# Selection bursts that wait and signal per slot, a new order of all steps, and zero products ahead of the last post products

## The chip, the cores and the metric

The kernel runs on one core of a Trainium2 chip. The metric is the device time of one execution in microseconds (us). Engines are named as the profile names them: PE is TensorE (PEld its weight loads), DVE is VectorE, ACT is ScalarE, POOL is GpSimd, SP is SyncE. Every engine works through its own list of instructions in order, and they meet only at semaphores.

## The reference

32 graphs of 256 nodes with 64 features each, with a dense 0/1 adjacency (about one pair in eight joined). Two layers, each followed by a residual sum and a layer norm without gain:

1. A PNA layer. With `h_mod[n, m] = x[n] W_a + x[m] W_b + b`, every node n takes, over its neighbours m, the mean, the maximum, the minimum and the standard deviation. The four are concatenated, also times `log(deg+1)/4.86` and times `4.86/log(deg+1)`, joined with x, and multiplied by `W_post` ("the post products").
2. A gated layer: two linear layers with relu, a sum over the neighbours through the adjacency ("message"), then a GRU cell whose gates come from message and state.

Mean and standard deviation are matrix products with the adjacency. The maximum and the minimum over neighbours are not, and they are the bulk of the work.

## The kernel before

**How maximum and minimum are made.** The 256 nodes are cut into 52 groups of 5. For each graph and each group, a table of 32 columns holds the maximum over each of the 32 subsets of the group's five value vectors (`TABLE`, four doublings on DVE; 128 rows: 64 features for the maximum, and 64 negated for the minimum). Transposed tables (`TP`, PE, copied out by ACT) stand on 32 partitions per group, four groups to a tile, 13 tiles to a graph. Which subset of a group is present among a node's neighbours is a one-hot of 32 rows per node (`M`: match products on PE in bf16, then a relu on ACT). A *selection* multiplies the two: one product of 32 rows by 256 columns in f32 picks, for every node, the subset's maximum. Four such products, one to each 32-row strip of PE's array, cover a tile.

**Slots, bursts, folds.** The results lie in `main_ps`, six PSUM banks, in three slots of two banks each (`main_slot`: slot number modulo 3). A slot holds 1024 f32 columns: two groups of each of two tiles. A graph has 13 slots. The first one is copied to `ext` by ACT (step `FIRST`, semaphore `taken`); the other twelve are folded into `ext` by DVE with a running maximum (step `FOLD`, semaphore `folded`). PE fills slots in *bursts* (`SELECT`, function `select_tiles`, L666): one burst d of a pair of graphs takes two tiles, eight products, sixteen PE instructions, and fills slots 2d and 2d+1. In a burst whose two tiles are of one graph, products u = 0, 1 of both tiles go to the first slot and u = 2, 3 of both to the second. Burst 6 has the last tile of one graph and the first of the next; there a drain of PE stands between its halves. Before its first product a burst waits until the old contents of both slots are folded or taken; after its last product it signals once (`selected`), and folds and copies wait for that.

**Everything else.** All other PE results go through the two banks of `pool_ps`, step by step in turn; each step may start when ACT has emptied the step two before it (`filled`, `emptied`). `V` makes the values, `SQ` the neighbour sums, `STAT` (POOL) and `STD` (ACT, a square root) the mean and the deviation, `MST` their transpose, `U` the post products of one graph (twelve PE instructions), then `AMP`, `ATT`, `YPART`, `YH`, `SQH`, `VARH`, `ROOTH`, `H` the first norm, `HT`, `M1`, `M2`, `MSG`, `GA`, `GB` the second layer, `NEW` its tanh, and `MINUS` to `OUT` the end of it.

**What sets the order.** Work is done in 16 pairs of graphs. Each step has three written numbers: for a middle pair, for the first pair and for the last. `in_order` sorts all steps of all pairs by 40 x pair + number, and each engine walks through its own part of the list. So steps of several pairs interleave, and an engine's order is nothing but these numbers. In the last pair the late steps of POOL run on DVE. `idle_products(n)` issues n bf16 products of zeros of 512 columns; eleven stand at the start and, in the last pair, some before `HT` (30), `M1`, `M2`, `MSG` (7) and `GB`.

**The start.** SP and ACT load the first weights and inputs; PE's first real step waits for `first_in` (four loads) and `v_pre` (DVE's constants, the last of them a negation of `wc_pm` that itself waits for all four loads).

The lines that matter: L605 zero products, L666 selection products, L657 match, L645 table transpose, L625 `MST`, L704 to L706 post products, L713 `HT`, L767 and L768 gates, L1052 fold, L854 `STD`, L841 ACT's plain copies, L936 and L937 gates out.

## Time and profile before

| what | us |
|---|---|
| three runs: lowest, median, highest | 660.83, 662.48, 664.80 |
| the profiled execution, its own time | 660.98 |
| its span, first to last instruction | 659.2 |
| busy: PE, DVE | 599.4 (91%), 595.9 (90%) |
| busy: ACT, POOL | 484.7 (74%), 371.2 (56%) |
| mean granted TensorE clock | 0.987 of full |

Busy is the share of the span in which an engine has an instruction in work. PE's products are pipelined, so that a busy PE need not be at its peak. In a row of the timeline the first number is the start from the beginning of the span, the second the time that the row's instructions cover, and the bracket gives the idle time just before and what ended it. A group that runs on without a pause is merged into one row.

### The profile page before, as it was taken

How to read it: one execution, taken by the hardware profiler on the slowest of the kernel's cores; microseconds unless marked ns; L12 is line 12 of the kernel's file. 1: busy time of each engine (PE TensorE's matmuls, PEld its weight loads, DVE VectorE, ACT ScalarE, POOL GpSimd, SP SyncE). 2: the span in 40 equal slices, each digit the busy share in tenths (PEclk: the TensorE clock that was granted, in tenths of full speed). 3: DMA queues.
4: the chain of work that ended last, by engine and by line, in shares of the span. 5: the costliest groups of instructions: out<-in, count | busy, mean ns of one | idle time of the engine just before them, and what ended most of it. 6: DMA issues, size and time to landing. Idle time of an engine off the chain costs nothing.

```text
span 659.2 us, 16419 instructions
## 1 busy us (share of the span) xinstructions
PE 599.4 (91%) x5723; PEld 413.3 (63%) x5725; DVE 595.9 (90%) x696; ACT 484.7 (74%) x981; POOL 371.2 (56%) x671
## 2 busy tenths in 40 slices
PE   7888999999999999999999999999999999998782
PEld 4565666666666666666666666666666766665551
DVE  4999999999999999999999999999999999998933
ACT  3674677778787878878887777878787787876522
POOL 3741548455565756657484665647476565657522
PEclk8999999999999999999999999999999999999987
DMA  3200001010000101010010101001010100000000
GB/s 100 74 6 19 20 5 38 5 37 5 22 18 5 46 6 45 5 29 20 5 46 5 45 7 45 5 7 41 5 46 5 29 30 6 10 1 9 1 17 17
DMA packets 22844, 14.64 MB, mean 22 GB/s; under 512 B 12266, under 2 KB 22636, under 8 KB 22764
## 3 DMA queue, kind: packets, MB, share of 16 engines
q1 hardware_dynamic: 22602, 13.56, 7.3%
q8 instruction: 48, 0.79, 0.5%
q14 instruction: 32, 0.26, 0.1%
q10 hardware_dynamic: 162, 0.03, 0.0%
HBM read 11.49 MB, written 2.10 MB: 21 GB/s over the span
## 4 chain that ended last, share of the span: by engine, by line
PE 63%; DVE 18%; issue 9%; POOL 6%; ACT 4%; POOLq 0%; DVEq 0%; ACTq 0%
PE main_ps L666 27%; DVE ext L1052 14%; PE pool_ps L657 6%; PE pool_ps L767 4%; PE pool_ps L645 4%; PE pool_ps L704 3%; PE pool_ps L706 3%; PE pool_ps L705 3%; PE main_ps L605 2%; PE pool_ps L633 2%; PE pool_ps L635 2%; PE pool_ps L750 2%; PE pool_ps L616 2%; DVE ext_h L1072 1%; PE pool_ps L725 1%
## 5 line engine op out<-in xcount | busy, mean ns | idle before, releaser
L1052 DVE TENSOR_TENSOR ext<-main_ps,ext 128x1024 f32<-128x1024 f32 x384 | 469.5, 1223 | 32.9 <-PE main_ps L666 18.3
L666 PE MATMUL main_ps<-onehot,tab_t 32*128 32x256 f32 x3328 | 243.8, 403 | 24.4 <-DVE ext L1052 20.3
L666 PEld LDWEIGHTS main_ps<-onehot,tab_t 32*128 32x128 f32 x3328 | 149.5, 184 | 85.3 <-DVE ext L1052 56.3
L890 ACT ACTIVATE onehot<-pool_ps,mbias 128x512 f32<-128x512 f32 (+1 forms) x224 | 144.3, 653 | 34.5 <-PE pool_ps L657 32.7
L657 PE MATMUL pool_ps<-adjt_all,match 128*128 128x256 bf16 x448 | 85.5, 277 | 10.7 <-ACT u_p L906 6.0
L841 ACT ACTIVATE tab_t<-pool_ps 128x512 f32<-128x512 f32 (+1 forms) x128 | 64.2, 513 | 29.3 <-PE pool_ps L645 27.7
L1064 DVE TENSOR_TENSOR table<-table,c_val 128x104 f32<-128x104 f32 (+3 forms) x128 | 76.7, 600 | 4.9 <-ACT c_val L841 4.6
L645 PE MATMUL pool_ps<-ident,table 128*128 128x128 f32 x416 | 71.5, 286 | 3.6 <-DVE table L1064 1.3
L657 PEld LDWEIGHTS pool_ps<-adjt_all,match 128*128 128x128 bf16 x448 | 31.3, 97 | 59.2 <-ACT onehot L890 15.2
L645 PEld LDWEIGHTS pool_ps<-ident,table 128*128 128x128 f32 x416 | 47.1, 141 | 27.0 <-ACT onehot L890 8.9
L489 POOL TENSOR_TENSOR r_h<-n_parts,rz 128x256 f32<-128x256 f32 x15 | 10.9, 726 | 79.4 <-ACT n_parts L937 79.4
L841 ACT ACTIVATE ext<-main_ps 128x1024 f32<-128x1024 f32 x32 | 32.8, 1025 | 9.7 <-PE main_ps L666 9.7
L767 PE MATMUL pool_ps<-w_gru,mh 128*128 128x256 f32 x128 | 38.0, 393 | 1.1 <-ACT mh L928 0.9
L854 ACT ACT_TABLE_LOAD x30 | 38.5, 1283 | 0.5
L616 PE MATMUL pool_ps<-c_sq,adj_f 128*128 128x129 f32 x256 | 36.2, 285 | 0.3 <-ACT tab_t L841 0.2
L1268 POOL TENSOR_TENSOR adjt_all<-adj_f,zero 128x512 bf16<-128x512 f32 x32 | 33.2, 1038 | 4.7 <-DVE wc_pm L1205 4.7
L704 PE MATMUL pool_ps<-w_ext,ext_r 128*128 128x192 f32 x128 | 33.8, 346 | 2.3 <-DVE ext_r L1078 2.1
L616 PEld LDWEIGHTS pool_ps<-c_sq,adj_f 128*128 128x128 f32 x256 | 31.8, 195 | 5.7 <-issue 3.6
L1275 POOL TENSOR_SCALAR log_c<-log_deg 128x4 f32<-128x4 f32 x16 | 3.8, 235 | 51.2 <-ACT log_deg L945 51.2
L906 ACT ACTIVATE u_p<-pool_ps 128x384 f32<-128x384 f32 x32 | 15.7, 490 | 22.1 <-PE pool_ps L706 21.5
L705 PE MATMUL pool_ps<-w_ms,ms_t 128*128 128x192 f32 x128 | 31.9, 332 | 0.0
L706 PE MATMUL pool_ps<-w_x,x_t 65*128 65x192 f32 x128 | 31.9, 330 | 0.0
(152 smaller groups left out, 961.8 us busy)
## 6 DMA issues: line engine op xcount, KB each, us to landing
adj_f<-in_adj_tr SPq DMA_DIRECT2D x32, 256.0 KB, 2.9
x_t<-in_x_tr SPq DMA_DIRECT2D x32, 64.0 KB, 2.1
out<-y_out SPq DMA_DIRECT2D x32, 64.0 KB, 2.2
match<-in_match SPq DMA_DIRECT2D x1, 448.0 KB, 3.9
w_ext<-in_w_post SPq DMA_DIRECT2D x2, 48.0 KB
w_ms<-in_w_post SPq DMA_DIRECT2D x2, 48.0 KB
ident<-in_ident SPq DMA_DIRECT2D x1, 64.0 KB, 4.1
w_s<-in_w SPq DMA_DIRECT2D x4, 16.0 KB, 1.9
```

Of the source, the lines that this page charges most:

```text
L616: i = pe.matmul(pool_ps[:, c + nh * N:c + nh * N + 2 * D + 1], adj_fp[:, half, r], c_sq[b][:, half, :], start=(half == 0), stop=(half == H ...
L645: i = pe.transpose(pool_ps[:, c + (t - t0) * P:c + (t - t0 + 1) * P], table[b][:, GT * t:GT * (t + 1), :].rearrange("p g c -> p (g c)"), i ...
L657: last = pe.matmul(pool_ps[:, c + (t % 2) * N:c + (t % 2 + 1) * N], match[:, i, :], adj_of(q, b)[:, half, :], start=(n == 0), stop=(n == l ...
L666: return pe.matmul(main_ps[:, at:at + N], tab_t[b][rows, i * P:(i + 1) * P], onehot[i // 2][rows, t * N:(t + 1) * N], start=True, stop=True)
L704: pe.matmul(o, ext_r[:, r], w_ext[:], start=True, stop=False)
L705: pe.matmul(o, ms_t[b][:, r], w_ms[:], start=False, stop=False)
L706: i = pe.matmul(o, of_pair(x_t, q, b)[:, r], w_x[:], start=False, stop=True)
L767: pe.matmul(o, mh[:, b * N + nh * P:b * N + (nh + 1) * P], w_gru[b][:], start=True, stop=False)
L841: return act.activation(o, i, ACT.Copy)
L890: act.activation(onehot[d][:, 0:n], pool_ps[:, c:c + n], ACT.Relu, bias=mbias[:]).then_inc(emptied, 1)
L1052: dve.tensor_tensor(ext[b][:], main_ps[:, c:c + 2 * BANK], ext[b][:], ALU.max).then_inc(folded, 1)
L1064: dve.tensor_tensor(table[b][:, :, n:2 * n], table[b][:, :, 0:n], v, ALU.max).then_inc(tabled, 1)
```

## The change

1. **Waits per slot.** `select_tiles` no longer waits for both slots before its first product. It waits for the first slot's old contents (`free(s0 - 2)`), does u = 0, 1 of its first tile, and waits for the second slot (`free(s0 - 1)`) ahead of u = 2.
2. **Signals per slot.** In a burst of one graph `selected` is raised by one after u = 1 of the second tile (first slot done) and by one after u = 3 (second slot done). Burst 6 raises it by two at its end. Folds and `FIRST` wait for their own slot, `TP` and `M` copies for the whole burst.
3. **Order.** All numbers of all steps are new.
4. **The last pair.** Eight zero products also stand before its post products of the second graph (`U`, 1); all zero products write to another bank, and in the last pair they wait until all folds but two are done. ACT does a sigmoid of a dummy column just before the last pair's `GA`.
5. **The start.** The load of `wc_pm` has its own semaphore `values_in`; ACT issues its three loads without waiting for DVE's first constants.

```diff
-IDLE_BEFORE = {'HT': 30, 'M1': 2, 'M2': 2, 'MSG': 7, 'GB': 2}
+IDLE_BEFORE = {("U", 1): 8, ("HT", 0): 30, ("M1", 0): 2, ("M2", 0): 2, ("MSG", 0): 7, ("GB", 0): 2}
...
-def burst_of(s):
-    return s // 2
+def burst_through(s):
+    return s - s % 2 + 2
+def slot_through(s):
+    return burst_through(s) if s % (2 * SLOTS) in (SLOTS - 1, SLOTS) else s + 1
...
-                if some(n := folds_before(s0 - 1)):
-                    pe.wait_ge(folded, n)
-                if some(n := s0 - 1 - folds_before(s0 - 1)):
-                    pe.wait_ge(taken, n)
+                def free(n):
+                    if some(f := folds_before(n)):
+                        pe.wait_ge(folded, f)
+                    if some(n - folds_before(n)):
+                        pe.wait_ge(taken, n - folds_before(n))
...
+                free(s0 - 2)
                 if b0 == b1:
                     for b, i in pair_of:
                         for u in range(GT):
+                            if i == i0 and u == 2:
+                                free(s0 - 1)
                             last = one_group(b, i, u, slots[u // 2] + u % 2 * BANK + i % 2 * N)
+                            if i == i1 and u % 2:
+                                last.then_inc(selected, 1)
                 else:
                     for u in range(GT):
                         b, i = pair_of[u // 2]
+                        if u == 2:
+                            free(s0 - 1)
                         one_group(b, i, u, slots[u // 2] + u % 2 * BANK)
                     pe.drain()
...
-                last.then_inc(selected, 1)
+                    last.then_inc(selected, 2)
...
-                    if q.j == NPAIR - 1 and name in IDLE_BEFORE:
-                        idle_products(IDLE_BEFORE[name])
+                    if q.j == NPAIR - 1 and (name, b) in IDLE_BEFORE:
+                        pe.wait_ge(folded, folds_before(2 * SLOTS * NPAIR - 2))
+                        idle_products(IDLE_BEFORE[name, b])
...
             def gates_out(q, k, c, t0):
+                if q.j == NPAIR - 1 and t0 == 0:
+                    act.activation(blank[:, 1:2], blank[:, 0:1], ACT.Sigmoid)
...
-            act.wait_ge(v_pre, 1)
-            act.dma_start(w_tok[D:D + 1, D:2 * D], row(b_pre)).then_inc(first_in, 16)
             act.dma_start(w_tok[0:D, 0:D], w_pre[D:2 * D, :]).then_inc(first_in, 16)
             act.dma_start(w_tok[0:D, D:2 * D], w_pre[0:D, :]).then_inc(first_in, 16)
+            act.dma_start(w_tok[D:D + 1, D:2 * D], row(b_pre)).then_inc(first_in, 16)
+            act.wait_ge(v_pre, 1)
...
-            dve.wait_ge(first_in, FIRST)
+            dve.wait_ge(values_in, 16)
```

Sorting the new numbers as `in_order` does gives, for a middle pair j (a bracket is the offset of the pair to which the step belongs):

```
PE before  SELECT3 TP1.0 SQ1 M1.2 | SELECT4 MST0 TP1.1 TP0.3 | SELECT5 TP1.3 V0[+1] M1.1 | SELECT6 SQ0[+1] M1.3 |
           SELECT7 TP1.2 M0.0[+1] | SELECT8 HT[-1] V1[+1] M1[-1] | SELECT9 M1.4 U0 MST1 M0.2[+1] M1.5 | SELECT10
PE after   SELECT3 TP1.0 SQ1 M1.2 | SELECT4 MST0 TP0.3 TP1.3 M1.1 | SELECT5 TP1.1 V0[+1] | SELECT6 SQ0[+1] M1.3 |
           SELECT7 MST1 TP1.2 M0.0[+1] | SELECT8 HT[-1] V1[+1] M1[-1] | SELECT9 M1.4 U0 M1.5 M0.2[+1] | SELECT10
ACT before TP0.3 NEW TP1.3 V0[+1] SQH M1.1 FIRST1 SQ0[+1] M1.3 STD1 TP1.2 M0.0[+1] ... LOG M1.4 U0 MST1
ACT after  TP0.3 SQH TP1.3 M1.1 NEW TP1.1 V0[+1] STD1 FIRST1 SQ0[+1] M1.3 MST1 TP1.2 M0.0[+1] ... M1.4 LOG U0
DVE        TABLE1.1 to TABLE1.3 move from among the second graph's folds to behind them and among the next
           pair's first folds; VARH moves ahead of FOLD0.12; the rest of DVE's list is nearly the same.
```

The other bursts of a middle pair keep what stands between them. In the first pair the new PE list begins `W_TURN V0 V1 M0.0` (before: `V0 W_TURN M0.0`, `V1` after `TP0.0`), and `W_GRU` moves into the second pair. In the last pair `SQ1` moves from between `SELECT1` and `SELECT2` to behind `SELECT2`, and `MSG`, `GA`, `GB` of the pair before, which stood behind `SELECT7` and `SELECT8`, stand behind `SELECT8`, `SELECT9` and `SELECT10`. DVE has `CENTRE` between `FOLD0.12` and `FOLD1.1` there, where it had nothing. SP's loads stand in another order, each still pairs ahead of its use.

## Rows read from the trace of the kernel before

**Rows 1.** Busy time by stage (us from the span's start), and two groups of instructions

```profile
54.00:584.00 530.00, 500.93 (x4928) 349.31 (x4927) 503.61 (x554) 419.13 (x842) 315.98 (x574) 1.00 0.07 21
584.00:627.00 43.00, 35.51 (x351) 23.82 (x350) 38.85 (x40) 26.51 (x52) 22.75 (x39) 1.00 0.03 7
...
L1052 DVE TENSOR_TENSOR ext<-main_ps,ext 128x1024 f32<-128x1024 f32 x384 | 469.5, 1223 | 32.9 <-PE main_ps L666 18.3
L666 PE MATMUL main_ps<-onehot,tab_t 32*128 32x256 f32 x3328 | 243.8, 403 | 24.4 <-DVE ext L1052 20.3
```

**Rows 2.** Timeline of DVE in a middle pair: folds with idle time before them

```profile
333.99 5.04 DVE L1052 TENSOR_TENSOR ext<-main_ps,ext 128x1024 f32<-128x1024 f32 x4 [0.32 <-PE main_ps L666]
...
339.50 1.22 DVE L1052 TENSOR_TENSOR ext<-main_ps,ext 128x1024 f32<-128x1024 f32 x1 [0.29 <-PE main_ps L666]
```

**Rows 3.** Timeline of PE in the same pair: bursts 4 to 8, and some neighbours

```profile
332.70 1.15 PE L666 MATMUL main_ps<-onehot,tab_t 32*128 32x256 f32 x16
...
335.27 1.15 PE L666 MATMUL main_ps<-onehot,tab_t 32*128 32x256 f32 x16 [0.25 <-DVE ext L1052]
...
337.83 1.54 PE L666 MATMUL main_ps<-onehot,tab_t 32*128 32x256 f32 x16
...
340.78 1.15 PE L666 MATMUL main_ps<-onehot,tab_t 32*128 32x256 f32 x16
...
343.34 1.15 PE L666 MATMUL main_ps<-onehot,tab_t 32*128 32x256 f32 x16 [0.61 <-DVE ext L1052]
...
347.60 0.49 PE L704 MATMUL pool_ps<-w_ext,ext_r 128*128 128x192 f32 x2
...
349.56 0.38 PE L625 MATMUL pool_ps<-ident,m_s 128*128 128x128 f32 x2
350.38 0.67 PE L657 MATMUL pool_ps<-adjt_all,match 128*128 128x256 bf16 x4 [0.44 <-ACT u_p L906]
```

**Rows 4.** Timeline of ACT there: NEW's table load, V0's first copy, SQH, FIRST1, STD1's table load

```profile
335.53 1.28 ACT L958 ACT_TABLE_LOAD   x1
...
337.64 0.26 ACT L841 ACTIVATE table<-pool_ps 128x52 f32<-128x52 f32 x1 [0.23 <-PE pool_ps L635]
...
338.49 0.45 ACT L951 ACTIVATE squares_h<-y_h 128x256 f32<-128x256 f32 x1
...
339.49 1.02 ACT L841 ACTIVATE ext<-main_ps 128x1024 f32<-128x1024 f32 x1
...
341.59 1.28 ACT L854 ACT_TABLE_LOAD   x1
```

**Rows 5.** Timeline of DVE in the last pair: the fold behind burst 7

```profile
610.02 1.22 DVE L1052 TENSOR_TENSOR ext<-main_ps,ext 128x1024 f32<-128x1024 f32 x1 [1.34 <-PE main_ps L666]
```

**Rows 6.** The tail: busy time and clock of the last post products, then the timeline

```profile
628.10:631.90 3.80, 3.73 (x12) 3.70 (x14) 0.67 (x2) 0.42 (x1) 0.72 (x1) 0.55 0.02 4
...
632.09 6.42 PE L605 MATMUL main_ps<-idle 128*128 128x512 bf16 x29
...
637.17 0.43 DVE L465 TENSOR_TENSOR h<-y_h,stats_h 128x256 f32<-128x256 f32 x1 [1.74 <-POOL stats_h L1285]
...
638.35 0.38 PE L713 MATMUL pool_ps<-ident,h 128*128 128x128 f32 x2
...
646.40 1.28 ACT L936 ACT_TABLE_LOAD   x1 [1.20 <-PE pool_ps L768]
...
647.54 0.27 PE L768 MATMUL pool_ps<-b_parts,ones_p 128*128 128x256 bf16 x1
...
648.24 0.39 ACT L936 ACTIVATE rz<-pool_ps 128x256 f32<-128x256 f32 x1
```

**Rows 7.** Timeline of the start: values, first weight transpose (PE), second graph's first table (DVE)

```profile
5.96 1.20 PE L633 MATMUL pool_ps<-x_t,wc_pm 65*128 65x256 f32 x2
...
8.00 0.25 PE L774 MATMUL pool_ps<-ident,w_tok 65*64 65x65 f32 x1 [0.39 <-DMA ident<-in_ident]
...
14.10 0.88 DVE L1064 TENSOR_TENSOR table<-table,c_val 128x104 f32<-128x104 f32 x1 [2.24 <-ACT c_val L841]
```

In the rows of stages the columns are: start and end, length, then busy time (and instructions) of PE, PEld, DVE, ACT and POOL, the granted clock as a share of full, the share of the DMA engines, and GB/s.

102 lines of the change are left out of this document (51 added, 51 removed), and 40 rows, old and new, of tables (GPSIMD_STEPS, POOL_STEPS).

## The prediction, made before the changed kernel was run

> **What bounds the kernel now.** First the busy times by stage [rows 1]: in the 530 us of the middle fourteen pairs DVE is busy for 503.6 and PE for 500.9, both about 95%. Neither is the bound alone. The group of folds says the rest: 384 folds of 1223 ns are 469.5 us, the largest block, and 32.9 us of idle time stand before them, of which 18.3 are put down to PE. The selection products have 20.3 us of idle time put down to the folds. The two wait for each other in turns, and that ring is what the change touches.
>
> The timelines of one middle pair show how it turns [rows 2, 3]. Take burst 4: it starts at 332.70, takes 1.15 (sixteen instructions of 403 ns each in the mean [rows 1], so they run side by side), ends at 333.85, and the fold of its first slot starts at 333.99, after 0.32 us of idle: 0.14 from the end of a burst to the fold. That fold ends at 333.99 + 1.22 = 335.21, and burst 5, which needs its slot, starts at 335.27: 0.06 from a fold to a burst. So a turn in which both wait costs 0.06 + 1.15 + 0.14 = 1.35 from one fold's end to the next slot, while DVE has one fold (1.22 and some 0.03 to hand over) to do: it stands still for about 0.1, counted from hand-over to hand-over some 0.05. The folds with more idle before them (0.32, 0.29) lie behind bursts that PE reached late or that are long: burst 4 comes directly behind other PE work, and burst 6 has the drain and takes 1.54 instead of 1.15.
>
> PE's own idle time is as telling. In the pair it stands still for 0.25 before burst 5, 0.61 before burst 8 and 0.44 ahead of M0.2, where it waits for ACT to empty the post products [rows 3]. Elsewhere one product follows the other: burst 6 starts 2.56 and burst 7 5.51 after burst 5, both directly behind other PE work. The ring is therefore a path that is mostly PE's, with a fold in it where PE waits.
>
> **Waits per slot.** Where PE waits for the second slot, u = 0, 1 of the first tile are now done before. What is left is u = 2, 3 of the first tile and all of the second. The last two strips of the array still have two tiles each to do after the wait, as before, so the burst ends no earlier and PE leaves it at the same time. The first slot is ready earlier, since its last two products no longer share the strips' time with what went before them: by at most half of the burst, 0.58, and at least 0; I take 0.4. That is more than the 0.05 that DVE loses in a plain turn, so those losses go, about five a pair, 0.25 us of idle. But a turn starts only when PE is there. In bursts that PE reaches late (4, 6, 7 here) both slots are free at the start, and the first signal comes with the last group of products, almost at the old time. And because the path is PE's there, DVE's gain of 0.05 elsewhere is waited away at the next late burst. I put the gain of steady pairs from this part at 0.
>
> What the extra wait costs where it is already met: the post products from 347.60 and the transpose at 349.56 stand twelve times 0.163 apart, although that transpose waits for three semaphores first [rows 3]. So a wait that is met opens no gap: 0. The other end is the drain, 1.54 - 1.15 = 0.39 a burst. I take 0, the nearer row, since a drain waits for results and a met wait does not. Waits for `taken` hang only on FIRST, which comes once in thirteen slots. Behind the blocked u = 2 in PE's list stand the rest of the burst and all later steps; they stood behind the same fold before, so nobody waits longer. SP's and POOL's queues are not touched.
>
> The signals: one more increment in twelve of thirteen bursts. No row shows a burst with two; the bounds are 0 and one hand-over of 0.14. I take 0, as the first increment now falls inside the burst. The Trainium skill, page "TensorE: Matmul & The Clock Gate", section "The cost: per-tile semaphore tail", says that increments of products on several tiles are done one after the other, about 26 ns each. By that the sum would be at most 16 x 12 x 0.026 = 5 us worse, an estimate, if all lay on the path.
>
> **The order in a middle pair.** PE's transpose MST1 goes from behind U0 to behind burst 7. There PE stood still for 0.61 [rows 3], so it fits. It leaves the full stretch between bursts 9 and 10: its 0.38, some 0.28 of it not under its neighbours. But M0.2 waits for ACT to empty U0 either way (0.44), and in ACT's new list the log, with a table load of the kind of the 1.28 loads in [rows 4], stands behind M1.4 and directly ahead of U0, so that U0 comes out 0.1 to 0.2 later. Gain 0.1, at most 0.28.
>
> Against it: ACT's new list has STD1 ahead of FIRST1. From the end of M1.1's copy, which I estimate at 0.8 after burst 5's start, come NEW (a table load of 1.28 and a tanh), TP1.1's copy, V0's five copies (338.49 - 337.64 = 0.85), STD1 (1.28 and a root) and FIRST1 (1.02) [rows 4]. The three short ones cost about as much as SQH's 0.45 each: 1.28 + 0.45 + 0.45 + 0.85 + 1.28 + 0.45 + 1.02 = 5.8, thus FIRST1 ends 6.6 to 6.7 after burst 5's start. Before, it ended at 339.49 + 1.02 = 340.51, that is 5.24 after. The first fold of the second graph starts one burst and one hand-over behind burst 7: 5.51 + 1.15 + 0.14 = 6.80. So FIRST1 is just in time. But SQ0's copy, on which the moved MST1 waits, then comes at 6.9 to 7.0 instead of directly behind the old FIRST1, MST1 and TP1.2 and M0.0 follow hand over hand with ACT, and burst 8 starts about 8.4 after burst 5 instead of 343.34 - 335.27 = 8.07: a loss of 0.2 to 0.3. VARH ahead of FOLD0.12 takes that fold's 0.29 of idle, but the same 6.80 for PE follows. TABLE1.1 to 1.3 move from a stretch where PE is late to another one: 0.
>
> Together 0 a pair, between -0.28 and +0.4. Over fourteen pairs: 0, from -3.9 to +5.6.
>
> **The last pair.** From 584 to 627 DVE is busy for 38.85 of 43.0, 90% [rows 1]; at the middle's 95% it would be done 2.0 earlier. The new list takes SQ1 away from bursts 1 to 2 and spreads MSG, GA, GB over bursts whose folds leave PE time. And behind burst 7 DVE stands still for 1.34 [rows 5]: CENTRE now fills 0.4 of it, and the slot is ready 0.4 earlier, as PE waits there. I take 0.45 for this place and 0.85 for the rest: -1.3, between 0 and -3.3.
>
> **The tail.** The clock falls to its lower level (1.2 GHz) where PE has waited for the last folds: the last post products take 3.80 with a granted clock of 0.55 of full [rows 6]; at the full clock they take 349.56 - 347.60 = 1.96 [rows 3]. Eight zero products directly behind the first graph's post products, at 6.42/29 = 0.22 each, fill 1.8 of the wait; they are over before the last fold's results are, so they delay nothing. Then the post products end 3.80 - 1.96 = 1.8 earlier. The 30 zero products behind them ran until 632.09 + 6.42 = 638.51, and HT at 638.35, although H was ready at 637.60; both chains move by the same 1.8, so HT comes 1.75 earlier. Bounds: 0 if the clock falls all the same, 2.5 if the zero products end before H. At the gates the table load of 646.40 goes ahead of its wait. The second gates' sigmoid stood at 648.24; its products end at 647.54 + 0.27 = 647.81, then 0.09: 647.90. Gain 0.35, not 1.28, since PE is next late. Tail: -2.1.
>
> **The start.** W_TURN now stands first, and it waits for `ident`, which landed for the product at 8.00 [rows 7]. So the values, which started at 5.96, come at 8.2: +2.2, whatever the three loads of ACT and `values_in` save. For it V1 follows at once, so DVE no longer waits 2.24 before the second graph's first table at 14.10, and four tables are done before the first fold. I take -1.0, between -2.7 and +2.2.
>
> **The sum.** -1.0 + 0 - 1.3 - 2.1 = -4.4. The profiled execution took 660.98, with 1.8 outside its span that stay: 656.6. The median of the runs is 1.5 above it, so 662.48 - 4.4 = 658.1. Faster by 0.66%. About 0.5% (3.3 us) is what a measurement can tell from no change: 659.2 to 665.8 is "same".
>
> **The rivals.**
> (a) MST1 is free and ACT keeps up: the path loses the full 0.28 a pair, 654.2. For it: the 0.61 of idle. Against: U0's wait.
> (b) The ring dissolves: all 18.3 us of the folds' idle time due to PE go; with the tail's 2.1, 642. Against: PE is 95% busy and most of the waits lie behind bursts that it reaches late.
> (c) ACT falls behind at STD1 and FIRST1, 0.4 a pair: 658.1 + 5.6 = 663.7, near no change.
> (d) The start gains nothing and loses its 2.2: 661.3.
> (e) The other side, slower than before: the wait between u = 1 and u = 2 splits the group of products that ran on four strips at once, also where it is met. At half of the drain's 0.39, in nine bursts a pair that PE reaches without a pause, this is 0.2 x 9 x 14 = 25 us, for PE has nothing to give there: 683. It decides from 0.04 a burst on, where it eats the 4.4. Against: the met wait at 349.56.
> (f) The two increments are done one after the other ahead of the fold's start: one hand-over of 0.14 before eight folds a pair is 15.7 us: 673.8. It is the skill's rule above, and the nearest row for its size is the 0.14.
>
> **Chances.** Forecast 0.48 (its own range 654.5 to 662, of which a quarter is "same"), (a) 0.17, (b) 0.05, (c) 0.15, (d) 0.05, (e) 0.07, (f) 0.03. Faster: 0.35 + 0.16 + 0.05 = 0.56. Slower: (e), (f) and the worse part of (c), 0.14. The rest, 0.30, is the same. The range 650 to 666 leaves out (b), (e), (f) and little more.
>
> **What would show it.** The fold's idle behind plain bursts (5, 8, 11) falls from some 0.05 to the bare hand-over, and that of burst 4 stays. Bursts of one graph still take 1.15 where PE finds both slots free; 1.3 or more is (e). The pair's period stays at 37.7 within 0.3; burst 8 starts 8.3 to 8.5 behind burst 5; at 8.1 with burst 10 earlier it is (a). The last post products take 2.0 at full clock, else the tail's 1.8 is wrong. No table load follows the last gates. The first values start at 8.2. The forecast is wrong as a whole if the period moves by over 0.4.

## The result, and the profile after

| kernel | median, us | lowest to highest | ratio to the kernel before, with its 95% interval |
|---|---|---|---|
| before | 661.89 | 660.83 to 664.80 | 1 |
| changed | 658.22 | 657.40 to 659.05 | 0.9943 (0.9918 to 0.9968) |

The change makes the kernel faster by 3.7 us, 0.57%. The prediction said 658.1 and 0.66%. The total is right by luck. The whole gain was predicted for the start, the last pair and the tail (-4.4 together) and nothing for the split waits and signals. The runs show the reverse: the split alone brings 4.9 us in the old order (e2), and everything else in the change, without the split, makes the kernel slower by 2.1 (e8). The experiments below take the two apart.

The page of the changed kernel, the two groups that face [rows 1] (busy time, mean ns of one | idle time before them, and what ended most of it):

```profile
L1075 DVE TENSOR_TENSOR ext<-main_ps,ext 128x1024 f32<-128x1024 f32 x384 | 469.1, 1222 | 33.6 <-PE main_ps L674 19.2
L674 PE MATMUL main_ps<-onehot,tab_t 32*128 32x256 f32 x3328 | 254.6, 403 | 4.5 <-ACT tab_t L861 1.5
```

The selection's idle time is gone from PE's side (24.4 us in [rows 1], 4.5 here), but its busy time grew by 10.8, and the folds wait as long as before (32.9, now 33.6). PE enters a burst while the second slot is still in use, and then stands inside it. That part of the wait now counts as busy. So the fallen idle number is no measure of a gain here; only starts and ends can tell.

Busy time by stage of the changed kernel (columns as in [rows 1]):

```profile
54.00:584.00 530.00, 502.49 (x4922) 354.54 (x4916) 503.71 (x553) 418.02 (x844) 317.81 (x573) 1.00 0.07 20
584.00:627.00 43.00, 39.05 (x364) 25.90 (x360) 38.57 (x42) 27.78 (x53) 23.56 (x40) 1.00 0.03 7
627.40:629.40 2.00, 2.00 (x12) 1.97 (x13) 0.18 (x1) 0.80 (x2) 1.56 (x3) 1.00 0.03 8
```

In the middle DVE and PE are as busy as before. The last row is the last post products: twelve instructions in 2.0 us at the full clock, where [rows 6] has 3.80 at 0.55.

Timeline of PE in the middle pair of [rows 3], the changed kernel, bursts 4 to 8:

```profile
332.66 1.15 PE L674 MATMUL main_ps<-onehot,tab_t 32*128 32x256 f32 x16
...
335.15 1.18 PE L674 MATMUL main_ps<-onehot,tab_t 32*128 32x256 f32 x16
337.72 1.54 PE L674 MATMUL main_ps<-onehot,tab_t 32*128 32x256 f32 x16
340.61 1.40 PE L674 MATMUL main_ps<-onehot,tab_t 32*128 32x256 f32 x16
342.05 0.44 PE L633 MATMUL pool_ps<-ident,m_s 128*128 128x128 f32 x2
343.44 1.15 PE L674 MATMUL main_ps<-onehot,tab_t 32*128 32x256 f32 x16
```

Bursts that find both slots free still take 1.15. Burst 5 has no idle time before it any more, and burst 7 takes 1.40, because it waits inside. Burst 8 starts 343.44 - 335.15 = 8.29 after burst 5; it was 8.07.

To see where time goes, I cut each execution at the same five marks, read from the PE and DVE timelines: the start of burst 5 in pairs 1, 5 and 14 (the first is pair 0), the end of the last fold, and the end of the span. All of the following kernels are told below; of e9, e11 and e12 it is enough here that they keep the old order and have the edits of the tail.

| stretch, us | before | changed | e2 split alone | e5 waits alone | e6 signals alone | e8 new order, joined | e3 m_r early | e9 | e11 | e12 tail alone |
|---|---|---|---|---|---|---|---|---|---|---|
| to burst 5 of pair 1 | 69.16 | 67.86 | 68.77 | 71.23 | 70.34 | 69.69 | 68.56 | 68.36 | 68.30 | 69.25 |
| pairs 1 to 5 | 152.59 | 153.84 | 151.68 | 152.25 | 152.14 | 154.35 | 151.22 | 151.60 | 151.65 | 152.61 |
| pairs 5 to 14 | 340.44 | 339.73 | 338.24 | 340.06 | 339.26 | 340.85 | 339.79 | 337.95 | 338.34 | 340.44 |
| pair 14 to the last fold | 64.50 | 64.36 | 64.27 | 65.31 | 65.80 | 67.60 | 64.43 | 64.71 | 64.25 | 65.87 |
| tail | 32.51 | 30.31 | 32.44 | 31.34 | 30.83 | 30.21 | 30.30 | 32.58 | 30.76 | 31.13 |
| span | 659.2 | 656.1 | 655.4 | 660.2 | 658.4 | 662.7 | 654.3 | 655.2 | 653.3 | 659.3 |

Each column is one execution, and the ends of a kernel vary more from one to the next than its middle. The changed kernel and e4 have the same instructions in the first row and take 67.86 and 68.99; e9 and e11, which differ by the place of one wait, part by 1.8 in the tail.

Changed minus before: -1.30 + 1.25 - 0.71 - 0.14 - 2.20 = -3.10. The prediction had -1.0, 0 (for the two middle stretches), -1.3 and -2.1. Set against e2, which has the split and nothing else, the changed kernel wins 0.9 at the start and 2.1 in the tail and loses 3.7 between them.

**Where the start's gain went.** Between pairs 1 and 5 the changed kernel loses 1.25. PE stands still there for POOL. POOL in pair 2 of the changed kernel, from the attenuation step on:

```profile
120.86 1.03 POOL L1300 TENSOR_TENSOR att<-log_c,m_ones 128x4 f32<-128x4 f32 x1
121.86 1.04 POOL L1291 TENSOR_TENSOR adjt_all<-adj_f,zero 128x512 bf16<-128x512 f32 x1
122.86 0.73 POOL L493 TENSOR_TENSOR z_part<-h_minus_n,rz 128x256 f32<-128x256 f32 x1
123.54 1.05 POOL L1291 TENSOR_TENSOR adjt_all<-adj_f,zero 128x512 bf16<-128x512 f32 x1
124.54 0.73 POOL L510 TENSOR_TENSOR y_o<-z_part,h_plus_n 128x256 f32<-128x256 f32 x1
125.22 0.62 POOL L526 TENSOR_TENSOR m_r<-m 128x256 f32<-128x256 f32 x1
125.92 0.61 POOL L526 TENSOR_TENSOR m_r<-m_r 128x256 f32<-128x256 f32 x1
```

And PE's message products behind it, the same kernel:

```profile
126.68 0.30 PE L769 MATMUL pool_ps<-adjt_all,m 128*64 128x256 bf16 x2 [1.43 <-POOL m_r L526]
```

The two subtractions `m_r` (step `M2R`) have to be done before the message products. In a middle pair `z_part` and `y_o` stand behind them; here they stand ahead. The reason is in the numbers: the steps of the first pair have numbers of their own (`ZPART` -414.33 and `YO` -405.82 there, -401.81 and -400.50 in a middle pair), and these meet the middle numbers of pair 1 (`M2R` at 40 - 444.21 = -404.21). In pair 3 the output's root does the same (1.39 of idle), and ahead of the last pair the next graph's statistics do (1.33).

### The profile page after: what moved, and what is told of

Same layout as the page of the kernel before. It is cut to its first block, busy times and chain, and to the rows that moved or that the text cites. A ratio compares the mean times of both kernels' runs of the same rounds, so it can differ in the third digit from the quotient of the medians.

```text
span 656.1 us, 16643 instructions
## 1 busy us (share of the span) xinstructions
PE 603.6 (92%) x5733; PEld 418.7 (64%) x5733; DVE 593.4 (90%) x696; ACT 482.8 (74%) x981; POOL 374.0 (57%) x671
## 4 chain that ended last, share of the span: by engine, by line
PE 70%; ACT 14%; issue 6%; DVE 4%; POOL 3%; DMA 1%; SPq 0%; POOLq 0%; ACTq 0%; DVEq 0%
PE main_ps L674 29%; PE pool_ps L665 7%; PE pool_ps L653 7%; PE pool_ps L786 4%; PE pool_ps L624 4%; ACT onehot L910 4%; ACT L968 3%; DVE ext L1075 2%; PE pool_ps L723 2%; PE pool_ps L769 2%; PE pool_ps L643 2%; PE pool_ps L641 2%; PE pool_ps L725 2%; PE pool_ps L724 2%; PE pool_ps L744 2%
## 5 line engine op out<-in xcount | busy, mean ns | idle before, releaser
L1075 DVE TENSOR_TENSOR ext<-main_ps,ext 128x1024 f32<-128x1024 f32 x384 | 469.1, 1222 | 33.6 <-PE main_ps L674 19.2
L674 PE MATMUL main_ps<-onehot,tab_t 32*128 32x256 f32 x3328 | 254.6, 403 | 4.5 <-ACT tab_t L861 1.5
L674 PEld LDWEIGHTS main_ps<-onehot,tab_t 32*128 32x128 f32 x3328 | 159.2, 184 | 61.5 <-issue 48.6
L910 ACT ACTIVATE onehot<-pool_ps,mbias 128x512 f32<-128x512 f32 (+1 forms) x224 | 145.8, 653 | 40.7 <-PE pool_ps L665 37.8
L665 PE MATMUL pool_ps<-adjt_all,match 128*128 128x256 bf16 x448 | 88.0, 279 | 14.1 <-ACT u_p L926 8.4
L861 ACT ACTIVATE tab_t<-pool_ps 128x512 f32<-128x512 f32 (+1 forms) x128 | 65.8, 514 | 29.6 <-PE pool_ps L653 29.3
L1087 DVE TENSOR_TENSOR table<-table,c_val 128x104 f32<-128x104 f32 (+3 forms) x128 | 73.7, 576 | 5.5 <-ACT c_val L861 5.3
L1095 DVE TENSOR_TENSOR ext_h<-ext 128x512 f32<-128x512 f32 x32 | 26.9, 842 | 1.8
```

The lines of the kernel that those rows point to most:

```text
L665: last = pe.matmul(pool_ps[:, c + (t % 2) * N:c + (t % 2 + 1) * N], match[:, i, :], adj_of(q, b)[:, half, :], start=(n == 0), stop=(n == l ...
L674: return pe.matmul(main_ps[:, at:at + N], tab_t[b][rows, i * P:(i + 1) * P], onehot[i // 2][rows, t * N:(t + 1) * N], start=True, stop=True)
L861: return act.activation(o, i, ACT.Copy)
L910: act.activation(onehot[d][:, 0:n], pool_ps[:, c:c + n], ACT.Relu, bias=mbias[:]).then_inc(emptied, 1)
L1075: dve.tensor_tensor(ext[b][:], main_ps[:, c:c + 2 * BANK], ext[b][:], ALU.max).then_inc(folded, 1)
L1087: dve.tensor_tensor(table[b][:, :, n:2 * n], table[b][:, :, 0:n], v, ALU.max).then_inc(tabled, 1)
```

## Experiments

Each is told against the kernel before, measured beside it; its median there was 661.8 for e1 to e4, 661.7 for e5 to e8, 661.1 for e9 to e12.

**e1_joined.** The changed kernel, waits and signals per burst again:

```diff
-                free(s0 - 2)
+                free(s0 - 1)
...
-                            if i == i0 and u == 2:
-                                free(s0 - 1)
...
-                            if i == i1 and u % 2:
-                                last.then_inc(selected, 1)
...
-                    last.then_inc(selected, 2)
+                last.then_inc(selected, 2)
```

Expected: 

> The changed kernel with its new order, start and tail, but with both waits of a burst before its first product again and its signal (an increment of two) behind its last product. My theory: the split is worth next to nothing, since PE leaves the burst at the same time either way; the first signal's lead shows only where DVE stands waiting. Then the median is 658.2 to 659.2, the fold behind a plain burst starts 0.14 after the burst's end instead of 0.10, and a pair of the middle takes 37.7 as before. Rival 1: the split is what brought the gain, by a shorter turn of the ring; then the period goes back to 37.75 and the last pair grows, together 661 to 662. Rival 2: the wait in the middle of a burst costs something where it is already met; then this kernel is faster than the changed one, 655 or less for 0.02 a burst.

Measured: 678.61, ratio 1.0252 (1.0231 to 1.0273). None of the three theories gives such a size. The turn shows why. DVE of e1_joined, two turns of a middle pair:

```profile
344.05 2.48 DVE L1069 TENSOR_TENSOR ext<-main_ps,ext 128x1024 f32<-128x1024 f32 x2 [0.43 <-PE main_ps L674]
346.81 2.48 DVE L1069 TENSOR_TENSOR ext<-main_ps,ext 128x1024 f32<-128x1024 f32 x2 [0.27 <-PE main_ps L674]
```

PE of e1_joined, the bursts between:

```profile
345.53 1.15 PE L674 MATMUL main_ps<-onehot,tab_t 32*128 32x256 f32 x16 [0.20 <-ACT tab_t L855]
```

The first of the two folds ends 1.22 after 344.05, at 345.27, and the burst starts at 345.53, 0.26 later; in most turns of this kernel it is 0.25 to 0.26. (The 0.22 in the expectation of e8 is counted from the start of the next fold.) In the kernel before it was 0.06 [rows 2, 3]. The edit had moved the wait for the fold: it stood ahead of the waits for ACT's copies, and I had put it behind them. So this kernel measured two things at once, and e8 takes them apart.

**e8_joined_folded_first.** As e1, with `free(s0 - 1)` ahead of the loop of `emptied` waits, where the kernel before had its wait:

```diff
+                free(s0 - 1)
                 pair_of = [divmod(2 * d + n, SLOTS) for n in range(2)]
                 for b, i in pair_of:
                     pe.wait_ge(emptied, ...)
                 (b0, i0), (b1, i1) = pair_of
-                free(s0 - 1)
```

Expected: 

> The changed kernel with waits and signals joined per burst, as e1_joined, but with the wait for the fold asked for first, ahead of the waits for the copies, as the kernel before had it. e1_joined took 678.6, and its bursts start 0.22 after the fold's end where those of the kernel before start 0.05 after: the wait that the program asks for first is carried by the product itself, the others stand as instructions of their own ahead of it. My theory: these 0.17, in about eight turns a pair where PE waits for a fold, are e1_joined's whole excess, 0.17 x 8 x 14 = 19 us; so this kernel starts its bursts 0.05 after the fold and takes 661 to 663, that is the changed kernel plus what the split is worth (4.9 in the old order, 3 to 5 here). Rival: the new order really needs the split, since its steps stand where only a split wait lets PE go on; then it stays above 670.

Measured: 663.80, ratio 1.0041 (1.0023 to 1.0058). The theory holds, its number is missed by 0.8. DVE of this kernel:

```profile
336.51 5.04 DVE L1069 TENSOR_TENSOR ext<-main_ps,ext 128x1024 f32<-128x1024 f32 x4 [0.22 <-PE main_ps L674]
```

PE of this kernel, the burst behind it, and a row of pair 14 that is used below:

```profile
337.78 1.15 PE L674 MATMUL main_ps<-onehot,tab_t 32*128 32x256 f32 x16
...
576.18 0.67 PE L641 MATMUL pool_ps<-x_t,wc_pm 65*128 65x256 f32 x2 [1.57 <-DMA x_t<-in_x_tr]
```

SP and PE of the changed kernel at the same place, the last load of x and its first use:

```profile
569.26 0.48 SPq L577 DMA_DIRECT2D x_t<-in_x_tr  x1
...
571.51 0.67 PE L641 MATMUL pool_ps<-x_t,wc_pm 65*128 65x256 f32 x2 [0.27 <-DMA x_t<-in_x_tr]
```

The first fold ends at 336.51 + 1.22 = 337.73, the burst starts at 337.78: 0.05. The trace shows which instruction carries the wait: the one that is asked for first sits on the first weight load of the burst, and the others become instructions of their own ahead of it. In e1_joined the wait for the fold is the first of two such instructions, at 345.31; the second follows at 345.43 and the weight load at 345.50. The order of two lines in the source is worth 14.8 us here. The Trainium skill, page "Perfetto Trace Analysis", section "Identifying Dependency Chains", says that an instruction which waits on several engines may have semaphore instructions put ahead of it with the further conditions. That is what stands in this trace. Where the wait that ends last stands two instructions ahead of the weight load, it costs 0.20 (0.26 against 0.05 to 0.06). From pair 5 to 14 e1_joined takes 351.94 and this kernel 340.85, 1.23 a pair, which is six such turns.

Set against the changed kernel, e8 says what the split is worth in the new order: 663.80 - 658.22 = 5.6. Not all of it need be the split. In the profiled execution the last-pair stretch takes 67.60, with a wait of 1.57 for a load of x in pair 14 and a granted clock of 0.50 from 578.0 to 581.4 behind it. This wait belongs to the new order. The last load of x, which is said above to stand pairs ahead of its use as all loads do, is issued at 569.26 in the changed kernel, 2.25 ahead of the product that needs it; in the kernel before it is issued over 15 us ahead. The changed kernel waits 0.27 for it, e3, e4 and e10 0.26 to 0.47, and e8, where it lands 3.3 after its issue and not 2.1, 1.57. In how many executions it lands late no run shows. In the undisturbed stretch from pair 5 to 14 the split is worth 340.85 - 339.73 = 1.1.

**e2_split_alone.** The kernel before with parts 1 and 2 of the change and nothing else; the diff is that of `select_tiles`, `burst_through` and `slot_through` above.

Expected: 

> The kernel before with nothing changed but the waits and signals of a burst, one per slot of two. My theory: the same as the kernel before, 661.2 to 661.9. Rival 1: the turn of the ring is shorter by 0.04 to 0.05 wherever both engines wait, some three bursts a pair, 0.15 x 14 = 2 us: 659.8. Rival 2: two increments or a met wait cost 0.02 or more a burst: 665.5 or more.

Measured: 656.96, ratio 0.9920 (0.9903 to 0.9938): 4.9 faster than before, and by its median faster than the whole change (the intervals overlap). My theory falls, and rival 1 had the right sign with half the size. Its PE timeline in the middle pair of [rows 3], bursts 7 and 8:

```profile
338.89 1.20 PE L671 MATMUL main_ps<-onehot,tab_t 32*128 32x256 f32 x16
...
340.82 1.73 PE L671 MATMUL main_ps<-onehot,tab_t 32*128 32x256 f32 x16
342.49 0.44 PE L729 MATMUL pool_ps<-ident,h 128*128 128x128 f32 x2
```

Its DVE timeline there:

```profile
340.14 3.74 DVE L1068 TENSOR_TENSOR ext<-main_ps,ext 128x1024 f32<-128x1024 f32 x3
```

In the kernel before, PE stood still for 0.61 ahead of burst 8 and DVE stood still behind it. Now PE walks into burst 8 0.55 ahead of the fold's end and is out of it at 342.55, 2.41 after the fold at 340.14 began, and DVE goes on without a pause: three folds follow one another in 3.74. The turn that had cost 1.35 costs DVE nothing more than its own time. In the mean of pairs 5 to 13 the folds behind bursts 5 and 8 stand 0.03 behind the fold before them, where both had 0.08 in the kernel before, and a pair takes 338.24 / 9 = 37.58 where it took 37.83. The idle time ahead of all folds of these nine pairs falls from 15.8 to 13.4, about as much as the stretch (2.2).

**e5_waits_alone and e6_signals_alone.** The old order, one half of the split each. e5 has e2's waits and one signal of two at the burst's end; e6 has the old waits and e2's signals:

```diff
e5:
-                            if i == i1 and u % 2:
-                                last.then_inc(selected, 1)
-                    last.then_inc(selected, 2)
+                last.then_inc(selected, 2)
e6:
+                free(s0 - 1)
                 pair_of = ...
-                free(s0 - 2)
-                            if i == i0 and u == 2:
-                                free(s0 - 1)
```

Expected of the first: 

> The kernel before in its old order, with the waits of a burst per slot, and its signal (an increment of two) once, behind the last product. e2_split_alone, which split both, was 4.9 us faster than the kernel before. My theory now: the waits bring it, because PE no longer stands still where only the second slot is late: the products of strips 0 and 1 of the first tile and the transitions into the burst are done by then, so PE leaves the burst earlier (burst 8 came 7.78 behind burst 5 there, 8.07 before). Then this kernel is at 657 to 658. Rival: the earlier first signal brings it, since DVE starts its fold ahead of the burst's end; then this kernel is at 661.5 to 662.

Expected of the second: 

> The kernel before in its old order, with both waits of a burst in their old place ahead of it, and its signals one per slot. By the theory that the waits bring the gain: 661.2 to 661.9, the same as before, although the fold behind a plain burst starts 0.10 instead of 0.14 after its end. By the rival, that the signals do: 657 to 658. If both are needed, each of the two kernels is above 660.

Measured: e5 661.96, ratio 1.0001 (0.9984 to 1.0018); e6 659.35, ratio 0.9962 (0.9945 to 0.9979). I had it the wrong way round: the waits alone bring nothing that can be measured, the signals alone 0.4%, both together 0.8%. From pair 5 to 14 the traces have 340.06 with the waits, 339.26 with the signals, 338.24 with both, against 340.44: -0.4, -1.2 and -2.2. So the signals bring about half by themselves, the waits next to nothing, and both together more than the sum of the two (-2.2 against -1.6). With the waits alone a burst that waited ends 1.19 after the fold's end instead of 1.20, but PE tells DVE of the first slot only when the second is filled. With the signals alone DVE hears 0.04 earlier, but PE starts as late as before. Why the two add to more than their sum is argued by this and not shown. The medians of e5 and e6 may hold something else too: their profiled executions have a stage at the low clock early on (a granted clock of 0.72 from 40 to 45 in e5, 0.84 from 60 to 70 in e6), and the first row of the table is 1 to 2 us longer for it.

Both kernels also answer the two rivals of a dearer burst. A second increment and a second wait in every burst are in e2, and it is faster. For the increments, the Trainium skill's tail of about 26 ns each ("TensorE: Matmul & The Clock Gate", "The cost: per-tile semaphore tail") does not show as a loss: the fold behind a burst of one graph that DVE waits for starts 0.10 to 0.14 after the burst's end in e2 and e6, at each such burst some 0.04 sooner than with one increment at the end (0.14 to 0.18, in [rows 2, 3] 0.14). How long one increment takes, these traces don't show.

**e3_rest_early.** The changed kernel with four numbers of POOL's list changed, so that `M2R` comes ahead of what does not belong there:

```diff
-    ("STAT", 0, 0): (-520.41, -541.62, -528.67)    ("ZPART", 0, 0): (-401.81, -414.33, -293.95)
+    ("STAT", 0, 0): (-520.41, -541.62, -523.00)    ("ZPART", 0, 0): (-401.81, -402.70, -293.95)
-    ("YO", 0, 0): (-400.50, -405.82, -264.91)      ("ROOTO", 0, 0): (-342.09, -368.88, -173.95)
+    ("YO", 0, 0): (-400.50, -401.50, -264.91)      ("ROOTO", 0, 0): (-342.09, -359.50, -173.95)
```

Expected: 

> The changed kernel with four numbers of POOL's list changed, so that the two subtractions m_r, on which the message products wait, stand directly behind POOL's conversions in every pair (in pairs 2 and 3 and ahead of the last pair, z_part and y_o, the output's root, and the statistics of the next graph stood ahead of them). My theory: these three places are what gave back the start's gain and ate the last pair's: PE stands still for 1.43, 1.39 and 1.33 ahead of the message products there, and burst 12 then comes 1.4 later than in a middle pair. All three go: 658.2 - 4.1 = 654.1, at most 0.5 of it taken by what is late next. Rival: the folds are the bound there and DVE only works off its backlog meanwhile; then PE's idle goes, but the folds' idle grows elsewhere and the median is 657.5 or more. Between: if only the two early places pay, 655.5.

Measured: 656.32, ratio 0.9917 (0.9895 to 0.9938), by the medians 1.9 faster than the changed kernel; the intervals overlap. POOL of this kernel in pair 2:

```profile
122.57 2.04 POOL L1291 TENSOR_TENSOR adjt_all<-adj_f,zero 128x512 bf16<-128x512 f32 x2
124.56 0.61 POOL L526 TENSOR_TENSOR m_r<-m 128x256 f32<-128x256 f32 x1
125.26 0.61 POOL L526 TENSOR_TENSOR m_r<-m_r 128x256 f32<-128x256 f32 x1
```

PE of this kernel:

```profile
126.02 0.30 PE L769 MATMUL pool_ps<-adjt_all,m 128*64 128x256 bf16 x2
```

The wait is gone, and pairs 1 to 5 take 151.22 instead of 153.84: -2.62 for the two early places (1.43 + 1.39 of idle). The third place pays nothing: the wait for `m_r` is gone too, but the last stretch takes 64.43 instead of 64.36. I had expected 654.1; the middle way that I named, only the early places, is what came.

The rows of this kernel show where the third place's gain goes. ACT, then PE:

```profile
583.96 1.28 ACT L874 ACT_TABLE_LOAD   x1 [1.12 <-POOL var_c L1254]
...
587.69 0.50 PE L665 MATMUL pool_ps<-adjt_all,match 128*128 128x256 bf16 x3 [1.33 <-ACT n_parts L960]
```

The edit put `M2R` ahead of the next graph's statistics on POOL, so these come later, and ACT now waits 1.12 for them ahead of `STD`. The gates' copies behind it end 28.6 after burst 5 of pair 14, as in the changed kernel, and PE waits 1.33 for them there, where it had waited 0.23. The wait has only moved.

**e7_first_ahead_of_std.** The changed kernel with `STD1` behind `FIRST1`, `SQ0` and `M1.3` in ACT's list:

```diff
-    ("STD", 1, 0): (-503.84, -516.32, -485.57),
+    ("STD", 1, 0): (-501.50, -516.32, -485.57),
```

Expected: 

> The changed kernel with one number of ACT's list changed: FIRST1 (the copy of the second graph's first slot) and SQ0's and M1.3's copies stand ahead of STD1 (a table load and a root), as in the kernel before; MST1 stays where the change put it. My theory: STD1 ahead of FIRST1 is what makes burst 8 start 8.29 behind burst 5 where the old order with the split has 7.78; with FIRST1 ahead, burst 8 comes by 0.2 to 0.4 earlier and the pair's period falls from 37.68 to 37.45, over 14 pairs 3.2 us: 655.0. Rival 1: MST1 now waits for STD1 and stands in PE's list directly behind burst 7, so PE stands still there instead and nothing is won: 658 to 659. Rival 2: the post products' wait for ACT (0.65 ahead of M0.2) takes the gain: 657.5 or more with burst 8 earlier but the next burst 5 not.

Measured: 675.43, ratio 1.0208 (1.0179 to 1.0237). A bad miss, by 20 us. It is rival 1, which I had priced at nothing. PE's waits in this kernel (in total, times, longest):

```profile
PE pool_ps L633 <- ACT m_s L874: 19.2, 13, 2.4
```

In the new order `MST1` (L633) stands directly behind burst 7, and it needs the deviation that `STD1` makes. Each time PE waits 1.5 for it. So the two moves of the change are one: `STD1` goes ahead of `FIRST1` because `MST1` goes behind burst 7. The second without the first costs 1.15 a pair (350.11 from pair 5 to 14 against 339.73). Both together put burst 8 0.2 later (8.29 for 8.07), the size that was predicted for the first; no run has the first alone.

**e4_no_eight.** The changed kernel without the eight zero products (`("U", 1): 8` taken out of the table).

Expected: 

> The changed kernel without the eight zero products behind the first graph's last post products; the thirty behind the second graph's stay. My theory: the granted clock falls to about half while PE waits for the last folds, the last post products take 3.8 instead of 1.9, and all behind them comes 1.8 later: 658.2 + 1.8 = 660.0. Rival: the thirty zero products hid these 1.8 (they end when they end, and HT waits for H in any case), so that the tail changes by 0.5 or less: 658.7.

Measured: 660.61, ratio 0.9976 (0.9957 to 0.9995): by the medians 2.4 slower than the changed kernel. Its tail is 31.97 against 30.31, thus 1.66 for the eight, at a full clock for the first part of the last post products and the low one for the rest. The rest of the medians' difference may be in the start: the profiled execution of this kernel has a granted clock of 0.66 between 35 and 40, and burst 5 of pair 1 comes 1.1 later than in the changed kernel, whose start is the same.

**e12_tail_alone, e9_split_old_order and e11_folded_first.** e12 is the kernel before with part 4 of the change. e9 is e2 with parts 4 and 5, thus the whole change but for the order. e11 is e9 with one line moved:

```diff
+                free(s0 - 2)
                 pair_of = [divmod(2 * d + n, SLOTS) for n in range(2)]
...
-                free(s0 - 2)
```

Expected of e12: 

> The kernel before with the tail's edits alone: eight zero products behind the first graph's last post products, the other bank for all zero products, and the sigmoid table's early load. By my prediction's step the tail is worth 2.1: last post products at the full clock, 1.75, and no table load behind the last gates, 0.35. So 661.7 - 2.1 = 659.6. Rival: the tail of the changed kernel was shorter only by its new order, so that this kernel stays at 661 or more.

Expected of e9: 

> The kernel before with the split of waits and signals, the eight zero products and the early sigmoid of the tail, and the loads of the start as the change has them, but with the old order of all steps. My theory: the split is worth 4.9 in the old order (e2_split_alone: 656.96) and the tail 2.1, while the new order is worth nothing or costs: 654.9, with the loads of the start between -0.5 and +0.5. So it is faster than the changed kernel (658.22) and than e3_rest_early (656.32). Rival: the tail's gain in the changed kernel belongs to its new last pair, and here only the split's gain shows: 656.5 to 657.5.

Expected of e11: 

> e9_split_old_order with the wait for the first slot's fold asked for ahead of the waits for ACT's copies, so that the product carries it. e1_joined against e8_joined_folded_first showed 15 us for the same exchange, where PE waits for that fold in nearly every burst. Theory: with the split, PE seldom waits for the first slot (its fold is done 1.3 earlier), and the wait that comes last is sometimes ACT's; so this is the same as e9_split_old_order within 1 us. Rival: PE waits for the first slot in two or three bursts a pair; then 0.17 x 2.5 x 14 = 6 us faster.

Measured: e12 662.19, ratio 1.0003 (0.9982 to 1.0024); e9 657.21, ratio 0.9930 (0.9907 to 0.9954); e11 657.02, ratio 0.9931 (0.9905 to 0.9957). The rival is right for e12 and for e9: in the old order the tail's edits bring nothing that can be measured. e11 is the same as e9, as the theory had it.

Why the tail's edits fail is seen in e9 against e11, which agree within 0.5 in every stretch up to the last fold and part in the tail, 32.58 against 30.76. Stages of e9:

```profile
615.00:620.00 5.00, 4.11 (x34) 2.60 (x30) 4.54 (x5) 2.57 (x5) 3.90 (x6) 0.74 0.00 0
620.00:625.00 5.00, 4.94 (x19) 4.22 (x17) 3.74 (x5) 0.49 (x1) 1.29 (x2) 0.58 0.11 26
```

Stages of e11:

```profile
615.00:620.00 5.00, 3.91 (x36) 2.35 (x37) 4.93 (x5) 2.97 (x6) 3.52 (x6) 1.00 0.00 0
620.00:625.00 5.00, 4.56 (x25) 3.38 (x25) 4.35 (x7) 0.64 (x2) 1.76 (x4) 1.00 0.11 26
```

In e9 the clock has fallen before the zero products are reached. PE of e9:

```profile
622.29 0.85 PE L721 MATMUL pool_ps<-w_ext,ext_r 128*128 128x192 f32 x2
...
624.42 1.67 PE L611 MATMUL main_ps<-idle 128*128 128x512 bf16 x7
625.93 0.49 PE L721 MATMUL pool_ps<-w_ext,ext_r 128*128 128x192 f32 x2
```

The first graph's post products run at the low clock (0.85 for two instead of 0.49), the zero products start late behind them, and the last post products, which in e11 begin 1.5 after the last fold, begin at 625.93, 3.3 after it. The zero products now stand in the way of what they were to speed up. In e12 the granted clock is 0.53 from 620 to 625, and what its tail gains (1.38) the stretch before loses (1.37). That gain is not the edits' either: e6, which has none of them, has the same two stretches (65.80 and 30.83 for 65.87 and 31.13). Its clock is low in the last bursts too (columns as in [rows 1]):

```profile
619.50:626.30 6.80, 6.05 (x38) 4.09 (x39) 5.03 (x5) 1.80 (x3) 4.71 (x8) 0.50 0.00 0
```

In the seven traces with the old order the clock falls in the last bursts in four (e5, e6, e9, e12), behind the last fold in two (before, e2), and in one not before the last gates (e11). In the first case the last post products run at the full clock in any event, in e6 without a zero product ahead of them, and the low stage has cost its time before. In the changed kernel the clock does not fall before the last gates. Its stage ahead of the end:

```profile
615.00:620.00 5.00, 4.88 (x47) 3.38 (x45) 4.80 (x5) 4.85 (x10) 0.33 (x1) 1.00 0.00 0
```

PE is busy for 4.88 of 5, since the new order has spread `MSG`, `GA` and `GB` over the last bursts; in the kernel before it is busy for 2.51 of the same 5. In all six traces with the new order and the eight products (changed, e1, e3, e7, e8, e10) the tail is 30.2 to 30.3. So the tail's gain is one of the new order's merits, with the zero products.

The early load of the sigmoid's table is a third matter. ACT of e12, the load and the second graph's gates:

```profile
645.37 1.28 ACT L934 ACT_TABLE_LOAD   x1
...
648.38 0.38 ACT L940 ACTIVATE rz<-pool_ps 128x256 f32<-128x256 f32 x1 [0.96 <-PE pool_ps L768]
```

ACT of the changed kernel, its last table load and the same gates:

```profile
616.93 1.28 ACT L959 ACT_TABLE_LOAD   x1
...
645.49 0.38 ACT L959 ACTIVATE rz<-pool_ps 128x256 f32<-128x256 f32 x1 [0.86 <-PE pool_ps L787]
```

In e12 the load is over before the first gates, as meant, and yet the second gates' sigmoid starts 9.87 behind `HT` (638.51), where the kernel before has 648.24 - 638.35 = 9.89 [rows 6]. In the changed kernel it is 645.49 - 635.90 = 9.59, but there the dummy sigmoid loads nothing: the table is in place since the gates of pair 14, and no load follows. So the 0.3 at the gates comes with the new order and not with the early load. What in the order brings it stays open.

**e10_values_first.** The changed kernel with the weights' transpose behind the values of both graphs:

```diff
-    ("W_TURN", 0, 0): (-543.75, -627.90, -515.26),
+    ("W_TURN", 0, 0): (-543.75, -592.00, -515.26),
```

Expected: 

> The changed kernel with the one number of the first weight transpose changed, so that the values of both graphs stand ahead of it and don't wait for the transpose's matrix, which lands at 7.9. By my prediction's step this wait costs 2.2 for the first values; they start at 6.0 instead of 8.03 here. Theory 1: the start's chain hangs on the first values, so burst 0 starts 1 to 2 earlier than at 14.06 and burst 5 of the first pair with it: 656.5 to 657.5. Theory 2: the tables and the matching that stand between them wait for other things (the conversion of the adjacency, the loads), so burst 5 comes within 0.5 of where it was: 658.0 to 658.6.

Measured: 658.27, ratio 0.9953 (0.9937 to 0.9969), the same as the changed kernel. PE of e10 at the start:

```profile
5.11 0.60 PE L641 MATMUL pool_ps<-x_t,wc_pm 65*128 65x256 f32 x2
...
12.08 2.09 PE L674 MATMUL main_ps<-onehot,tab_t 32*128 32x256 f32 x16 [0.29 <-ACT tab_t L861]
...
19.48 0.38 PE L665 MATMUL pool_ps<-adjt_all,match 128*128 128x256 bf16 x2 [1.99 <-POOL adjt_all L1291]
19.79 1.19 PE L674 MATMUL main_ps<-onehot,tab_t 32*128 32x256 f32 x16
```

The values start 2.9 earlier than in the changed kernel (8.03) and burst 0 starts 2.0 earlier (14.06), but then PE waits 1.99 for POOL's conversion of an adjacency, and burst 2 starts at 19.79 instead of 20.07, burst 5 at 28.59 instead of 29.03. From burst 2 on the start hangs on POOL, not on the values. Theory 2 holds.

## Why the prediction was right in its total and wrong in its steps

**The total: luck.** Of the -4.4 that were added up, the runs show -3.1 in the profiled executions and -3.7 in the medians, and they come from the part that was put at 0. The level, 658.1 for 658.22, owes 0.6 to its base besides: the prediction starts from a median of 662.48 of three executions, and that of the six beside the changed kernel is 661.89.

**The split: wrong.** The step that failed is "a turn starts only when PE is there. [...] DVE's gain of 0.05 elsewhere is waited away at the next late burst. I put the gain of steady pairs from this part at 0." It is refuted by e2: a pair takes 0.24 less, and the median falls by 4.9. The 0.25 us of idle time that were to go in a pair did go (15.8 - 13.4 in nine pairs), but they were not waited away. Two things were missed. In the late bursts the signal is earlier too, by the same 0.04, so that DVE reaches the next turn earlier. And the gain is not DVE's alone: a burst that waits ends 1.19 after the fold's end where it ended 1.20 after. That last is small (e5, the waits alone, wins 0.04 a pair), so "the burst ends no earlier" was nearly true of the single burst. The error was to go from the burst to the ring. The terms for the met wait and the second increment, both 0, hold.

**The order in a middle pair: about right, once it is seen by itself.** e8 against before, pairs 5 to 14: +0.41, thus 0.05 a pair, inside the -0.28 to +0.4. Burst 8 of the changed kernel starts 8.29 after burst 5, in the 8.3 to 8.5 that were predicted but for the last digit, and for the reason given: `FIRST1` ends 6.6 after burst 5's start, and `MST1` starts at 6.90, behind SQ0's copy. But with the split the new order costs more: 339.73 against 338.24, 0.17 a pair, 2.3 in fourteen. The prediction worked out each part against the kernel before and added them; it did not ask what the order costs once the split has sped up the ring.

**The start: right in sign, its size not settled, and wrong in what becomes of it.** -1.30 for -1.0 is what one pair of executions shows. Other kernels with the changed one's start reach the same mark at 68.10 (e7), 68.56 (e3) and 68.99 (e4), so that the gain lies between 0.2 and 1.3. The step ended at burst 5 of pair 1. It did not follow POOL's list through pairs 2 and 3, where the first pair's numbers meet the others, and there 2.6 are lost (e3), in which the start's gain and the split's gain of these pairs vanish. The wait of the values for `ident` came as predicted (8.03 for 8.2) and costs nothing in the end (e10).

**The last pair: mis-sized.** -1.3 was predicted and -0.14 came. 0.45 of it was put at burst 7, where the fold's wait did fall from 1.34 [rows 5] to 0.69, and 0.85 "for the rest", by the middle's busy share. The share did not rise: DVE is busy for 38.57 of 43.0 where it was for 38.85. The end of pair 14 loses what the last pair gains: burst 0 of pair 14 starts 0.64 earlier than in the kernel before, its burst 12 starts 0.76 later. 0.27 of this is the wait for the late load of x, told under e8. The wait for `m_r` of 1.33 is the largest, but what would follow without it is ACT's chain of `STD` and gates, which ends at the same time (e3). So the term that was missed is a chain through POOL and ACT at the seam to the last pair's numbers.

**The tail: right in size, in part for another reason.** -2.20 for -2.1. 1.56 of it has come when `HT` starts (11.66 behind the last fold before, 10.10 now), for the 1.75 that were predicted: the last post products run at the full clock in 2.0. 0.30 comes at the gates, for 0.35, but not by the early table load to which it was put down (e12). The remaining 0.34 lies behind the gates, where no step had put anything; most of it is the last sum on DVE, 0.43 now, which took 0.72 in the kernel before. e4 measures the eight products by themselves at 1.66, in one trace. What the step did not see is that they need the clock to be high when they begin. All six traces with the new order and the eight products have that; of three with the old order only e11.

**The signs named ahead.** Bursts of 1.15: yes. The period within 0.3 of 37.7: yes, 37.75 in the mean of pairs 5 to 13, where it was 37.83. The idle time behind the plain bursts at the bare hand-over: yes behind burst 5 (0.03), no behind burst 11 (0.09 for 0.12). Burst 4 should have kept its wait of 0.36; in the mean it is 0.16 in the changed kernel, 0.26 with the new order alone (e8) and 0.35 with the split alone (e2). No table load follows the last gates: yes, with the reservation above. What the sign "the period within 0.3" could not do is tell "both parts are 0" from "-0.24 and +0.17".

No kernel here beats the best of its neighbours clearly. e3 (656.32), e2 (656.96), e11 (657.02) and e9 (657.21) are all faster than the changed kernel by their medians, but their intervals overlap with each other and with its own. The old order's better middle and the new order's tail, in which the clock stays up, were not joined in one kernel.

## What to carry to other kernels

Where two engines wait for each other in a ring, split the waits and the signals together: the waits alone gave 0, the signals alone 0.4%, both 0.8%. A total that comes out right proves none of its terms; a kernel with each part alone does. When a predicted gain is argued away with "the next late stage waits it out", check whether the same edit moves that late stage too, and work out every further part against the kernel with the first part in it. Where lists are sorted by written numbers, look at each seam between two sets of numbers on every engine, the idle ones too.

## What the runs showed of the hardware that I had not expected

- Of several waits ahead of one PE product, the one that sits on the product's weight load let it start 0.05 after the fold's end; as the first of two instructions of their own ahead of it the same wait let it start 0.25 to 0.26 after. Over the kernel it was 678.61 against 663.80.
- Idle time can turn into busy time: the selection's idle time fell by 20 us and its busy time rose by 11, with a gain of under 4 us in all.
- The clock near the end is not the same in every execution of nearly the same instructions. From 615 to 620 and from 620 to 625 the granted clock was 0.74 and 0.58 in e9, 1.00 and 1.00 in e11, with PE busy for 4.11 and 3.91 of 5 in the first of the two, and the tails parted by 1.8. Where PE was busy for 4.88 of these 5 (the changed kernel) it stayed at full through the last gates.
- Taking a table load of 1.28 off the way to the first of the last two gates moved the sigmoid of the second by 0.02 (e12).
